# A cross-attention kernel on one core: the context's keys are computed transposed, with one key store for each tile of 128 rows

## What was changed

The weights and the context rows change sides in the key products: a key tile is now 128 rows of transposed keys (first or second halves of 4 heads) by 512 context rows, so that both operands of the rotary turn lie in the same partitions of two tiles. The key columns of the weight matrix are reordered on input for that, and the rotary table is laid out as 128 rows by 512 columns of cosine and of sine. VectorE adds the bias within the products (a column for each tile); the key transposes are gone. Each tile of keys is stored by a DMA of its own (8 for each block, 2 before), and the rows for the maxima are first copied by 4 small DMAs into a tile `km`. Maxima go by units of both heads (two matmuls, one reduction over 2 x 512), four for each block, two of them for the block itself and two in the next one. ScalarE copies the values without bias; the latents' values have the bias subtracted, and the attention's output gets it at its end. In the latents phase the bias matmuls now run ahead of the value projections. Tables and rows of the context are loaded at other places of the loop.

```diff
...
+KM_ROWS = [(slice(HD * e + 32 * half, HD * e + 32 * half + 32), (slice(32 * e, 32 * e + 32), half))
+           for e in range(2) for half in range(2)]
...
                 sp.wait_ge(hi_copied, 4 * PAIRS + PAIRS)
-                sp.dma_start(k.k_store(0, CTX_BLOCKS), kt_hi).then_inc(stored, 16)
+                for rows, tile in KM_ROWS:
+                    sp.dma_start(k.km[1][rows, :], kt_hi[tile[0], tile[1], :]).then_inc(km_in, 16)
+                for g in range(PAIRS):
+                    sp.dma_start(k.k_store(0, CTX_BLOCKS, g), kt_hi[:, g, :]).then_inc(stored, 16)
                 sp.wait_ge(lo_copied, 2 * PAIRS + PAIRS)
-                sp.dma_start(k.k_store(1, CTX_BLOCKS), kt_lo).then_inc(stored, 16)
+                for g in range(PAIRS):
+                    sp.dma_start(k.k_store(1, CTX_BLOCKS, g), kt_lo[:, g, :]).then_inc(stored, 16)
                 sp.wait_ge(v_copied, TT)
                 sp.dma_start(k.v_store(CTX_BLOCKS), v_out[:]).then_inc(stored, 16)
...
+                sp.wait_ge(km_in, 16 * len(KM_ROWS))
...
+                dve.wait_ge(bias_copied, 2)
+                for t in range(TT):
+                    dve.wait_ge(mm_ready, 2 * PAIRS + 2 + t + 1)
+                    v.tensor_tensor(v_out[:, :, t, :], mm[(t + 2) % 4][:].rearrange("p (a d) -> p a d", a=PAIRS),
+                                    k.kv_bias[:, D:2 * D].rearrange("p (a d) -> p a d", a=PAIRS),
+                                    ALU.subtract).then_inc(v_copied, 1)
+                dve.wait_ge(turned, 1)
+                for n in range(2):
+                    v.tensor_copy(k.bias_cols[:, n * CH:(n + 1) * CH],
+                                  tp[n][:].rearrange("p (c n) -> p c n", n=P)[:, :, 0]).then_inc(cols_copied, 1)
...
                 for n in range(2):
...
-                    a.activation(k.kv_bias[:, n * D:(n + 1) * D], mm[n][:], ACT.Copy).then_inc(v_copied, 1)
+                    act.wait_ge(mm_ready, 2 * PAIRS + n + 1)
+                    a.activation(k.kv_bias[:, n * D:(n + 1) * D], mm[n][:], ACT.Copy).then_inc(bias_copied, 1)
...
                 pe.wait_ge(beta_done, CH)
                 for n in range(2):
...
+                    pe.wait_ge(lo_copied, 2 * PAIRS + n + 1)
                     for c in range(CH):
                         m = t_.matmul(mm[n][:], beta_cols[:, c, :], wkv[:, c, n * D:(n + 1) * D],
                                       start=c == 0, stop=c == CH - 1)
                     m.then_inc(mm_ready, 1)
+                for t in range(TT):
+                    if t < 2:
+                        pe.wait_ge(lo_copied, 2 * PAIRS + t + 3)
+                    else:
+                        pe.wait_ge(bias_copied, t - 1)
+                    for c in range(CH):
+                        rows = slice(t * P, (t + 1) * P)
+                        m = product3(t_, mm[(t + 2) % 4][:], (lat_hi[:, c, rows], lat_lo[:, c, rows]),
+                                     (wkv_hi[:, c, D:], wkv_lo[:, c, D:]), c == 0, c == CH - 1)
+                    m.then_inc(mm_ready, 1)
+                for n in range(2):
+                    for c in range(CH):
+                        m = t_.transpose(tp[n][:, c * P:(c + 1) * P], k.kv_bias[:, (n * CH + c) * P:(n * CH + c + 1) * P],
+                                         k.ident[:])
+                m.then_inc(turned, 1)
...
+                load_tab(0, 0)
+                load_raw(1, 0)
+                load_tab(0, 1)
 
                 def body(i, u):
                     b = 2 * i + u
...
+                    sp.wait_ge(k_hi_done, 4 * b + 2)
+                    sp.sem_inc(passed, 1)
+                    if not is_zero(b):
+                        sp.wait_ge(mx_ready, TT * b)
+                        sp.sem_inc(passed, 1)
+                    for rows_, (part, g) in KM_ROWS:
+                        sp.dma_start(km[u][rows_, :], kt[u][part, 0, g, :]).then_inc(km_in[u], 16)
+                    for hl, done in enumerate((k_hi_done, k_lo_done)):
+                        if hl:
+                            sp.wait_ge(done, 4 * b + 2)
+                            sp.sem_inc(passed, 1)
+                        for tile in range(2):
+                            store_keys(i, u, hl, tile)
+                    for hl, done in enumerate((k_hi_done, k_lo_done)):
+                        sp.wait_ge(done, 4 * b + 4)
+                        sp.sem_inc(passed, 1)
+                        for tile in range(2, 4):
+                            store_keys(i, u, hl, tile)
+                    if before_end(i, u, 2):
+                        sp.wait_ge(k_mult, 8 * b + 8)
+                        sp.sem_inc(passed, 1)
+                        load_tab(*after(i, u, 2))
+                    if before_end(i, u, 3):
                         sp.wait_ge(norm_done, SUB * b + SUB)
                         sp.sem_inc(passed, 1)
...
+                        load_raw(*after(i, u, 3))
...
                 def body(i, u):
                     b = 2 * i + u
...
+                    def turn(n):
+                        pool.wait_ge(k_mult, 8 * b + 4 * n + 3)
+                        g.tensor_tensor(a_cos[n], a_cos[n], b_sin[n], ALU.subtract).then_inc(k_added, 1)
+                        pool.wait_ge(k_mult, 8 * b + 4 * n + 4)
+                        g.tensor_tensor(b_cos[n], b_cos[n], a_sin[n], ALU.add).then_inc(k_added, 1)
+
+                    def key_low(n):
+                        for m, turned in enumerate((a_cos[n], b_cos[n])):
+                            tile = 2 * n + m
+                            pool.wait_ge(k_hi_done, 4 * b + tile + 1)
+                            if not is_first(i) and tile == 0:
+                                pool.wait_ge(stored[u], STORES * i)
+                            g.tensor_tensor(kt[u][:, 1, tile, :], turned, kt[u][:, 0, tile, :],
+                                            ALU.subtract).then_inc(k_lo_done, 1)
+
+                    for n in range(2):
+                        turn(n)
+                        key_low(n)
+                    if before_end(i, u, 2):
+                        rstd_of(b + 2)
...
+                def products(i, u, tile):
+
+                    b, n = 2 * i + u, tile // 2
+                    dve.wait_ge(k_ready, 4 * b + tile + 1)
+                    if tile == 0:
+                        dve.wait_ge(tab_in[u], 16 * (i + 1))
+                    if not is_zero(b):
+                        dve.wait_ge(k_hi_done, 4 * (b - 1) + 2 * n + 2)
+                        dve.wait_ge(k_lo_done, 4 * (b - 1) + 2 * n + 2)
+                    first, second = ((a_cos[n], 0), (a_sin[n], 1)) if tile % 2 == 0 else ((b_sin[n], 1), (b_cos[n], 0))
+                    for out, trig in (first, second):
+                        v.scalar_tensor_tensor(out=out, in0=pj[tile][:], scalar=k.bias_cols[:, tile:tile + 1],
+                                               in1=tab[u][:, trig, :], op0=ALU.add, op1=ALU.mult).then_inc(k_mult, 1)
...
+                def unit_max(index, j, column):
+
+                    dve.wait_ge(mx_ready, index + 1)
+                    v.tensor_reduce(maxima[:, :, column(j)], mx[:], AX_X, ALU.max).then_inc(mx_done, 1)
...
                 def body(i, u):
...
                     b = 2 * i + u
...
+                    if before_end(i, u, 1):
+                        normalise(*after(i, u, 1))
+
+                    def earlier_max(j):
+                        if is_zero(b):
+                            unit_max(j, j, latent_column)
+                        else:
+                            unit_max(TT * b + j, j, lambda j: bass.ds(j * KB + b - 1, 1))
+
+                    products(i, u, 0)
+                    if is_zero(b):
+                        earlier_max(0)
+                    else:
+                        earlier_max(2)
+                    products(i, u, 1)
+                    if is_zero(b):
+                        earlier_max(1)
+                    else:
+                        earlier_max(3)
+                    products(i, u, 2)
+                    if is_zero(b):
+                        earlier_max(2)
+                    products(i, u, 3)
+                    if is_zero(b):
+                        earlier_max(3)
+                    if before_end(i, u, 1):
+                        low(*after(i, u, 1), 0)
+                        low(*after(i, u, 1), 1)
+                    if before_end(i, u, 2):
+                        norm_stats(*after(i, u, 2))
+                    if before_end(i, u, 1):
+                        low(*after(i, u, 1), 2)
+                    unit_max(TT + TT * b, 0, lambda j: bass.ds(j * KB + b, 1))
+                    if before_end(i, u, 1):
+                        low(*after(i, u, 1), 3)
+                    unit_max(TT + TT * b + 1, 1, lambda j: bass.ds(j * KB + b, 1))
...
+                def key_high(i, u, tile):
+                    act.wait_ge(k_added, 4 * (2 * i + u) + tile + 1)
+                    if not is_first(i) and tile == 0:
```

(195 more changed lines are left out.)

239 lines of the change are left out of this document (53 added, 186 removed).

## What the kernel has to compute

```python
def layer_norm(x, g, b):
    ...
    return (x - mu) * jax.lax.rsqrt(var + EPS) * g + b
def rope_rotate_k(k):
    ...
    neg_half = jnp.concatenate([-k_rope[..., half:], k_rope[..., :half]], axis=-1)
    k_rope = k_rope * cos + neg_half * sin
...
xn = layer_norm(x, gamma_x, beta_x)              # x: the context
ln = layer_norm(latents, gamma_l, beta_l)
q = (ln @ Wq).reshape(b, m, h, d)
kv_x = xn @ Wkv
kv_l = ln @ Wkv
...
k_x = rope_rotate_k(k_x)
k = jnp.concatenate([k_x, k_l], axis=2)
v = jnp.concatenate([v_x, v_l], axis=2)
attn = jax.nn.softmax(jnp.einsum('bhid,bhjd->bhij', q, k), axis=-1)
out = jnp.einsum('bhij,bhjd->bhid', attn, v)
return out @ Wo
```

## The kernel as it stood

| | before |
|---|---|
| median of 3 runs | 2415.43 us |
| the profiled execution: its own time / its span | 2416.9 us / 2415.0 us |
| span of the context's projection matmuls | 74.2 to 538.5 us |
| 200 to 500 us: PE busy | 285.72 us |
| 200 to 500 us: DVE busy | 249.48 us |
| 200 to 500 us: ACT, POOL busy | 87.98, 119.74 us |
| 200 to 500 us: granted TensorE clock, DMA share | 1.00, 0.33 |

### Its profile

One profiled execution on the slowest core, in us unless ns is written; L12 is line 12 of the kernel. 1 busy time (PEld: TensorE's weight loads), 2 busy tenths in 40 slices (PEclk: granted clock), 3 DMA queues, 4 the chain that ended last, 5 costly groups with the idle time before them and its releaser, 6 DMA issues. The chain is left out here.

```text
span 2415.0 us, 40033 instructions
## 1 busy us (share of the span) xinstructions
PE 2234.4 (93%) x13127; PEld 1132.7 (47%) x13239; DVE 1764.6 (73%) x2652; ACT 1134.1 (47%) x1722; POOL 990.5 (41%) x651
## 2 busy tenths in 40 slices
PE   6899999998989989989889999999999999999858
PEld 2344444442323223223247575756657575756433
DVE  6788888877979989978856666757565666667573
ACT  4232333223444444545456564646465565646353
POOL 0233343336979979968522222213031222222040
PEclk9999999998999999989899999999999999999978
DMA  3233333325322333333133324233333233242230
GB/s 122 77 110 109 109 111 125 110 74 164 90 78 85 85 120 89 85 113 87 45 114 123 114 88 147 72 106 96 122 96 124 97 123 114 88 137 82 87 107 20
DMA packets 156204, 244.05 MB, mean 101 GB/s; under 512 B 12096, under 2 KB 64448, under 8 KB 156096
## 3 DMA queue, kind: packets, MB, share of 16 engines
q1 hardware_dynamic: 156096, 242.44, 31.3%
HBM read 205.71 MB, written 36.70 MB: 100 GB/s over the span
## 5 line engine op out<-in xcount | busy, mean ns | idle before, releaser
L820 POOL TENSOR_TENSOR h_lo<-h_lo,probs 128x896 f32<-128x896 f32 (+1 forms) x272 | 546.8, 2010 | 48.6 <-ACT probs L931 28.1
L59 PE MATMUL l_mm<-l_xt_hi,wt_hi 128*128 128x256 f16 (+3 forms) x1568 | 420.2, 279 | 2.3 <-DVE l_xt_lo L1261 1.5
L61 PE MATMUL l_mm<-l_xt_hi,wt_lo 128*128 128x256 f16 (+3 forms) x1568 | 419.5, 278 | 0.4
L60 PE MATMUL l_mm<-l_xt_lo,wt_hi 128*128 128x256 bf16 (+3 forms) x1560 | 417.1, 278 | 0.0
L1220 POOL TENSOR_TENSOR l_rstd<-l_var_eps,neg_half 128x1 f32<-128x1 f32 x68 | 65.6, 965 | 847.1 <-DVE l_var_eps L1272 847.1
L931 ACT ACTIVATE probs<-sc 128x1024 f32<-128x1024 f32 x272 | 274.4, 1023 | 285.2 <-PE sc L979 232.3
L876 DVE TENSOR_TENSOR h_lo<-h_lo,probs 128x128 f32<-128x128 f32 (+1 forms) x272 | 290.6, 1068 | 22.9 <-ACT probs L931 22.2
L835 DVE TENSOR_REDUCE pmax<-mx 128x1024 f32 x204 | 248.9, 1220 | 36.8 <-PE mx L966 28.4
L990 PE MATMUL pv<-probs,vb 128*64 128x512 f32 x1088 | 267.1, 612 | 0.0
L978 PE MATMUL sc<-q_hi,ka 128*128 128x512 f16 x544 | 212.4, 390 | 8.4 <-ACT q_lo L914 5.2
L61 PE MATMUL l_tok<-wt_hi,h_lo 128*128 128x512 f16 x576 | 218.3, 379 | 1.7
(11 more groups left out here) (272 smaller groups left out, 3926.6 us busy)
## 6 DMA issues: line engine op xcount, KB each, us to landing
stage<-in_L_attn_Wf SPq DMA_DIRECT2D x64, 1024.0 KB, 5.4
keys<-wt_hi SPq DMA_DIRECT2D x34, 512.0 KB, 3.9
ka<-keys SPq DMA_DIRECT2D x136, 128.0 KB, 2.7
vb<-values SPq DMA_DIRECT2D x68, 256.0 KB, 2.8
stage<-in_ctx SPq DMA_DIRECT2D x16, 1024.0 KB, 5.2
values<-wt_lo SPq DMA_DIRECT2D x16, 1024.0 KB, 6.2
stage<-in_L_ffn_f SPq DMA_DIRECT2D x16, 1024.0 KB, 5.3
kh<-keys SPq DMA_DIRECT2D x68, 128.0 KB, 2.7
```

The lines of the kernel that those rows point to most:

```text
L59: pe.matmul(out, lh, rh, start=first, stop=False, **kw)
L60: pe.matmul(out, lh, rl, start=False, stop=False, **kw)
L61: return pe.matmul(out, ll, rh, start=False, stop=last, **kw)
L820: g.tensor_tensor(sums[:, mine], sums[:, mine], probs[j][:, mine], ALU.add)\
```

## Forecast, written ahead of the run

The prediction took TensorE to bound the context stage: 4.0 us a block saved less 1.7 us stall, 37 us in all; 2415 - 37 - 5 + 6.5, about 2381 us, 8 times in 10 between 2358 and 2403.

## Timing with the edit

The edit saved 2.8% of the run time.

The changed kernel takes 2346.47 us (median of 4 runs, 2345.95 to 2347.55) against 2414.85 us before on the same chip (median of 4 runs): a ratio of 0.9715, 95% interval 0.9698 to 0.9732.

A forecast was written before the change was run, and what follows sets the result against it.

The forecast's parts named there:

- a stall that did not come: Context block: TensorE's second pair of maxima matmuls waits for VectorE's doubled maximum, 1.7 us a block, leaving 2.3 us net gain.
- TensorE is the limit, and the key transposes are worth 1.8 us a block: Context stage: TensorE busy 285.72 of 300 us; removing 32 key transposes a block saves 1.8 us, 0.46 us for eight.
- four pairs for eight single matmuls save 0.9 us: Context block's maxima: eight single matmuls of about 0.4 us become four pairs of 0.6 us, 0.9 us less.
- the idle time before the maxima goes, 1.3 us: Context block: TensorE's idle time ahead of the maxima matmuls, 12.6 us in ten blocks, goes, saving 1.3 us each.
- VectorE's new order makes TensorE wait 1.7 us a block: Context block start: VectorE's normalisation, products and doubled maximum delay the second pair of maxima matmuls, 1.7 us of stall.
- The forecast chain: VectorE at block start: normalisation 3.4 us, two products of 0.7 us each, doubled maximum about 1.2 us, then the second pair.
- the head costs 6.5 us and the tail gives 5: Around the context stage: latents' values store, now last, adds 6.5 us; eight tail maxima shrink to two, 5 us less.
- the attention's change at nothing: Attention stage after the context: it keeps its matmuls, and the forecast sum has no term for it.

## Review

### Why the prediction was wrong: the direction held, and 27 us of the gain were given away to a stall that did not come

**What made the kernel faster.** TensorE bounds the context stage (busy 238.7 of 240 us in its steady part), and a block of it went from 28.93 to 24.28 us, 4.65 us less. Over 16 blocks that is 74 us. The other stages gave some back, and the kernel took 2346.47 us for 2414.85, 68 us less. Three quarters of the 4.65 are instructions that TensorE no longer has. Putting 32 matmuls of 128 columns back in place of the key transposes made the block 1.77 us longer (2372.62 us in all). Taking the maxima one head at a time again, eight slots for four, made it 1.72 us longer (2373.2 us). With both, and the maxima in one bank, it was 27.68 us, 3.40 longer.

The remaining 1.25 us is close to the time that TensorE sat idle for the maxima's reductions before (12.6 us in 10.4 blocks, 1.2 us each), against 0.06 us after. With single-head maxima, one shared bank did not bring that wait back (period 26.00 us with one bank and with two), so what is left for it is VectorE's earlier work and order: it was busy 249 us of 300 before and 172 us of 240 after. Most of the old wait lies at one place in each block. The timelines of the kernel before show VectorE with a whole normalisation (260.00 to 263.09 us) and the values' bias addition (0.68 us) ahead of the reduction that TensorE waits for:

```profile
263.62 0.67 DVE L490 TENSOR_REDUCE pmax<-c_mx 128x512 f32 x1
```

```profile
264.35 0.39 PE L637 MATMUL c_mx<-wt_hi,q_hi 64*128 64x512 f16 x1 [0.82 <-DVE pmax L490]
```

A second wait of 0.24 us in the block stands behind the rotary products of a key group. No kernel was run with only VectorE's order or only its load put back, so their shares stay open.

**That TensorE is the limit, and the key transposes are worth 1.8 us a block.** Right: 1.77 us measured.

**That four pairs for eight single matmuls save 0.9 us.** Too small. The step took a single matmul to cost 0.4 us and a pair, one matmul for each of two heads, 0.6 us. A place (slot) with a pair and one with a single matmul both take 0.63 us from the start of the projection matmul ahead to the start of the one behind, and 0.215 us of it are the matmul ahead: either costs 0.42 us. Halving the slots saved 1.72 us. This is a term mis-sized by 0.8 us a block, 13 us in all.

**That the idle time before the maxima goes, 1.3 us.** Right: 1.2 us a block before, 0.06 us after.

**That VectorE's new order makes TensorE wait 1.7 us a block.** This is the step that failed: 27 us in all, and TensorE waits 0.06 us a block. The forecast chain was VectorE's normalisation (3.4 us), two products, a maximum, then the second pair of matmuls. The wait is of the right kind, but its main term was too long. The old loop took 3.1 us for a normalisation (34.2 us for 44 instructions, which are eleven blocks), and at the new place it takes 1.9. Nor do the terms as written give 1.7 us: 3.4, 1.4 and 1.2 are 6.0 us against 5.8 us of TensorE's work (two key projections and a pair), a stall of 0.2. In the trace after, VectorE also first reduces the last pair of the block before (1.23 us from 276.53), which the chain left out. With it, and with 3.4 us for the normalisation in place of 1.9, these rows give a stall of about 1.5 us, by estimate.

Why the same four instructions take 1.9 us and not 3.1 is seen in the kernel before. There they ran beside GpSimd's additions, here single rows of VectorE, then of GpSimd:

```profile
260.00 0.77 DVE L448 TENSOR_SCALAR stage<-stage,c_mv,c_rstd 128x512 f32<-128x512 f32 x1
260.69 1.49 DVE L448 TENSOR_SCALAR stage<-stage,c_mv,c_rstd 128x512 f32<-128x512 f32 x1
262.11 0.53 DVE L448 TENSOR_SCALAR stage<-stage,c_mv,c_rstd 128x512 f32<-128x512 f32 x1
262.56 0.53 DVE L448 TENSOR_SCALAR stage<-stage,c_mv,c_rstd 128x512 f32<-128x512 f32 x1
```

```profile
259.08 1.41 POOL L422 TENSOR_TENSOR kr_lo<-kr,kr_hi 128x512 f16<-128x512 f32 x1 [0.82 <-ACT kr_hi L551]
260.45 1.45 POOL L418 TENSOR_TENSOR kr<-k_cos,k_sin 128x512 f32<-128x512 f32 x1
262.64 1.47 POOL L422 TENSOR_TENSOR kr_lo<-kr,kr_hi 128x512 f16<-128x512 f32 x1 [0.74 <-ACT kr_hi L551]
```

The first two run while GpSimd has an instruction that is not done, and each ends 0.28 us after that one has ended (260.49 and 261.90 us). The last two take 0.53 us: one runs alone, the other starts before GpSimd's next. GpSimd's own instructions were longer too (the same two lines take 1.16 and 1.27 us elsewhere in that block). At the new place GpSimd is idle, and all four take 0.54 us each, 1.91 us together.

The Trainium skill, "SBUF — State Buffer", section "SBUF: two separate sides", says that VectorE, in a mode that uses two ports or with two inputs in SBUF, and GpSimd share one pair of SBUF ports as an exclusive lock: whichever starts first has it for the whole instruction, and the other waits. The trace agrees: two of VectorE's instructions end shortly after the GpSimd instruction that was under way, and the GpSimd instruction that starts behind VectorE's last (262.64 us) takes 1.47 us instead of 1.16. No kernel was run in which GpSimd's work alone was moved, so this cause rests on the rows. They repeat: VectorE's 60 such instructions took from 0.53 to 1.49 us before, and from 0.54 to 0.55 us after.

With 1.5 us less in the chain than forecast the wait shrinks to about nothing, and that is what the profile shows: the maximum ends at 282.03 us and TensorE wants it at about 281.9. Doing the normalisation twice (1.91 us more) brought a stall of 1.82 us at that very matmul and 30.0 us in all, so the place has no slack left.

**That the head costs 6.5 us and the tail gives 5.** The head is the stretch ahead of the context stage, where the latents' values store now comes last; the tail is the one behind it, where six of the eight last maxima are gone. The head cost 4.3 us (first key projection at 78.5 for 74.2 us), since the latents' values store is issued at 67.92 us with nothing behind it to hide it; TensorE idled 4.56 us. The tail gave 6.4 us: 7.3 us from the last value projection to the attention's first load, 13.7 before. Both steps held in kind, 2.2 and 1.4 us off.

**Left out.** The forecast put the attention's change at nothing. Its first scores come 11.2 us behind its first load, against 6.9 before, now waiting for the load of the high keys, `kh`. Loading the high and low keys in two transfers instead of one changed nothing (2346.59 us), and the cause stays open. The attention from its first scores on took 703.9 us against 700.0; it took from 698.9 to 706.0 us in the six edited kernels, so that difference can't be told from variation between executions.

**The sum.** The forecast's own terms, 2415 less 37, less 5, plus 6.5, give 2379.5 us, not 2381; that is small beside the rest.

### What to carry to other kernels

Where TensorE is the limit, count its switches as well as its matmuls: a matmul of 64 rows between full ones cost 0.42 us where a full one costs 0.215, and a second one on the other half of the rows was free. Take a duration from rows that have the neighbours that the instruction will have, not from a mean over the old loop: away from GpSimd's work VectorE's fp32 normalisation was 1.6 times as fast (1.91 us for 3.09). In a chain of waits count also what the engine must finish before the chain begins. And when an experiment meets a forecast total, check the steady period beside it: the two savings taken back gave the old time to 0.1%, with about 20 us of it from other places.

### What the runs showed of the hardware

Two matmuls of 64 rows on the two halves of the array, issued one behind the other, took the same slot of 0.63 us as one, between full 128-row matmuls 0.215 us apart. The Trainium skill, "TensorEngine Tiling (Array Packing)", section "Tiling Modes", says that changing the tiling mode drains TensorE while tiles of one mode run in parallel; the two slots of 0.63 us agree with that.

With the maxima one head at a time in one bank TensorE waited 5.0 us for a reduction in the first block, and the matmuls behind that wait stood 0.40 to 0.43 us apart instead of 0.215, that is at 1.2 GHz instead of 2.4. Three more waits of 1.8 us were followed by the same. The granted clock from 84 to 100 us was 0.68, where the changed kernel had 1.00:

```profile
86.98 0.60 PE L661 MATMUL c_mx<-km,q_hi 64*128 64x512 f16 x1 [4.98 <-DVE pmax L525]
87.52 0.61 PE L63 MATMUL c_pj<-xt_hi,wt_hi 128*128 128x512 f16 x1
87.92 0.63 PE L64 MATMUL c_pj<-xt_lo,wt_hi 128*128 128x512 bf16 x1
88.34 0.63 PE L65 MATMUL c_pj<-xt_hi,wt_lo 128*128 128x512 f16 x1
88.77 0.63 PE L63 MATMUL c_pj<-xt_hi,wt_hi 128*128 128x512 f16 x1
```
